# Decoder layer: where DVE splits a pair's score maxima within a step of the cross-attention loop

## The chip, the cores and the metric

The kernel runs on one core of a Trainium2 chip. Its time is the device time of one execution, in microseconds (us). Times below are medians of such executions, or belong to one profiled execution whose trace is read.

## The reference, cut to what matters

A pre-norm decoder layer over 32 sequences of 128 tokens with 128 features: linear self-attention, cross-attention to 77 context tokens, and a mixture of 16 experts with a shared expert. The part around the change is the cross-attention, with 16 heads of 8 features:

```
q, k, v = [exp(z), exp(-z)] for z = x . fm_w + fm_b     # 16 positive features per head
scores  = q . k / sqrt(128)                             # 128 queries x 77 keys, per head
attn    = softmax(scores)                               # over the 77 keys
x       = x + concat(attn . v) . fc_w + fc_b
```

## The kernel before, in words

The kernel goes through four phases: layer norms and self-attention; feature maps of the cross-attention; the cross-attention itself (phase 3); router and experts. Each engine has its own program, written out by hand in order, and the engines meet at semaphores only. The change lies in phase 3.

**Parts.** q and k are kept as three bf16 parts each. Their products are formed by one matmul over 96 rows (six products of parts, 16 features each). The parts lie in DRAM, and are loaded in groups of four sequences, into `qst` and `kst`, of which there are three buffers. A load of a group is twelve DMAs (L637, L638). For groups 2 to 7 POOL issues them, group 3 onwards as soon as PE has done all shifted scores of the group whose buffer it takes (L885).

**Two score passes.** For each sequence PE first forms the scores queries by keys (`scores`, L665), in three units of 6, 5 and 5 heads, four sequences ahead. DVE takes the negated maximum over the keys of each unit (`maxima`, L769). For each pair of sequences DVE splits the 128 x 32 maxima into three bf16 parts in `mpart` (`parts`, four instructions, L777 to L783, each of which waits for the one before). PE transposes them (`turn_shift`, L676), ACT copies the result out as `mT` (L835), and SP sends it in two DMAs into three further rows of `qst` (L646). The second pass (`shifted`, L691, four units of four heads per sequence) then yields keys by queries with the maximum already subtracted, ACT takes the exponential (L841), and PE multiplies with the values (`attend`, L702).

**Order of one step.** The loop runs over 32 sequences b. A step of PE is, in order: shifted unit 0 and scores unit 0 of b+4; in even b `turn_shift` of pair b/2+1; shifted unit 1 and the four `attend` of b-1; shifted unit 2 and scores unit 1; `turn_back(b-2)` (L720); shifted unit 3 and scores unit 2; `turn_values(b-1)` (L711); `project(b-2)` (L726). `turn_shift` waits for the last of the four part instructions, and for the residual addition of sequence b-3 (L675), because it shares a PSUM bank with it.

A step of DVE is: three maxima of b+4; the residual addition of b-2 (L800), which waits for `project(b-2)`; division of b-1 by the softmax sum (L790, L794), which waits for `turn_values(b-1)`; the layer norm statistics of b-2 (L803); and, in odd b, the parts of pair (b+4)/2 (rounded down). PE transposes them in step b+1, and needs their DMAs at the start of step b+3. A score unit may be written when the maximum of the unit two before it has been taken (L663).

Of the kernel before, what the change touches and what calls it, by code (L numbers as in the profile page):

```python
# [29 lines left out]
def decoder_layer(nc, t, out):  # L30
    B, S, D = t["x"].shape
# [6 lines left out]
    JP = 4  # L38
# [3 lines left out]
    JA = 2  # L42
# [10 lines left out]
    with ExitStack() as ctx:  # L53
# [104 lines left out]
        def wait_on_copy(v, semaphore, value):  # L158

            v.wait_ge(semaphore, value)  # L160
            v.tensor_copy(carrier[:], eps[:])
# [602 lines left out]
        def dve_phase3(v):  # L764
            def maxima(b, u):
                h0, h1 = UNITS[u]
                n = b * len(UNITS) + u
                v.wait_ge(s["ap"], n + 1)
                v.tensor_reduce(mx[:, b % JA, h0:h1], bank[n % 2][:, 0:(h1 - h0) * KEYS].rearrange("p (h k) -> p h k", k=KEYS),  # L769
                                AX.X, ALU.max, negate=True).then_inc(s["amax"], 1)  # L770

            def parts(g):

                v.wait_ge(s["amax"], (g + 1) * (3 * JA))
                if g > 0:
                    v.wait_ge(s["mTp"], g)
                v.tensor_copy(mpart[:, :, 0], mx[:]).then_inc(s["mhi"], 1)  # L777
                v.wait_ge(s["mhi"], g + 1)
                v.tensor_tensor(mres[:], mx[:], mpart[:, :, 0], ALU.subtract).then_inc(s["mres"], 1)
                v.wait_ge(s["mres"], g + 1)  # L780
                v.tensor_copy(mpart[:, :, 1], mres[:]).then_inc(s["mmid"], 1)
                v.wait_ge(s["mmid"], g + 1)
                v.tensor_tensor(mpart[:, :, 2], mres[:], mpart[:, :, 1], ALU.subtract).then_inc(s["mlo"], 1)  # L783

            def divide(b):
                v.wait_ge(s["tavp"], b + 1)
                if b > 0:
                    v.wait_ge(s["x2"], b)
                av = bank[6][:].rearrange("p (h w) -> p h w", w=32)
                v.reciprocal(rden[:], av[:, :, EX:EX + 1].rearrange("p h o -> p (h o)")).then_inc(s["rden"], 1)  # L790
                v.wait_ge(s["rden"], b + 1)
                if b > 0:
                    v.wait_ge(s["t2p"], b)
                v.tensor_tensor(avn[:], av[:, :, 0:EX], rden[:].rearrange("p (h o) -> p h o", o=1).broadcast_to([P, HEADS, EX]),  # L794
                                ALU.mult).then_inc(s["avn"], 1)

            def add_attention(b):
                v.wait_ge(s["xb2"], b + 1)
                v.wait_ge(s["fcp"], b + 1)
                v.tensor_tensor(xs[:, b], bank[7][:, FC], xs[:, b], ALU.add).then_inc(s["x2"], 1)  # L800

            def statistics(b):
                v.bn_stats(stats3[:, b], xs[:, b]).then_inc(s["stat3"], 1)  # L803

            v.wait_ge(s["ones_rows"], 1)
            for b in range(JP):
                for u in range(len(UNITS)):
                    maxima(b, u)
                if b % JA == JA - 1:
                    parts(b // JA)  # L810
            for b in range(B):
                for u in range(len(UNITS)):
                    if b + JP < B:
                        maxima(b + JP, u)
                if b >= 2:
                    add_attention(b - 2)
                if b >= 1:
                    divide(b - 1)
                if b >= 2:
                    statistics(b - 2)  # L820
                if b % JA == JA - 1 and b + JP < B:
                    parts((b + JP) // JA)
            add_attention(B - 2)
            divide(B - 1)
            statistics(B - 2)
            add_attention(B - 1)
            wait_on_copy(v, s["x2"], B)
            statistics(B - 1)
# [537 lines left out]
        @block.vector  # L1366
        def _(v):
            dve_phase0(v)
            dve_phase1(v)
            dve_phase2(v)  # L1370
            dve_phase3(v)
            dve_phase4(v)
# [59 lines left out]
```

## Time and profile before

| | |
|---|---|
| median of 3 runs | 582.62 us (581.94 to 584.21) |
| the profiled execution's own time | 582.8 us |
| its span, first to last instruction | 580.7 us |
| granted TensorE clock, mean | 0.877 |
| busy: PE, DVE, ACT, POOL | 449.3, 310.8, 270.4, 222.6 us |

The span is divided by engine; "idle before" is the time in which an engine had nothing to run, and the name behind it is what ended that time. PEclk is the share of full clock that TensorE was granted: 1.0 is 2.4 GHz and 0.5 is 1.2 GHz, and a stretch that holds both lies between them. Phase 3 is the stretch from about 200 to 397 us.

### The profile page before, as it was taken

What the parts mean: (1) busy time and instruction counts of PE and PEld (TensorE: products, weight loads), DVE (VectorE), ACT (ScalarE), POOL (GpSimd) and SP (SyncE); (2) the same over time, 40 slices, a digit from 0 to 9 for tenths busy, and PEclk for the clock granted to TensorE, in tenths of its full rate; (3) what the DMA queues carried; (4) which work ended last, traced back from release to release, by engine and by line L of the source; (5) the groups of instructions that cost most, each with busy time, mean ns of one, the idle gap of its engine ahead of it and who ended that gap; (6) DMA issues with size and microseconds to landing.
All of it is one profiled execution on the core that took longest, in us unless ns stands there. A gap on an engine that the chain in (4) does not pass through costs nothing.

```text
span 580.7 us, 11022 instructions
## 1 busy us (share of the span) xinstructions
PE 449.3 (77%) x3793; PEld 334.9 (58%) x3794; DVE 310.8 (54%) x890; ACT 270.4 (47%) x610; POOL 222.6 (38%) x293
## 2 busy tenths in 40 slices
PE   0378888777676568888788878895989996999960
PEld 0246666554443457777678767772455664777750
DVE  5477886633665954455555555336395322445433
ACT  0455565347776135555565555562564221333320
POOL 3124322175885473250550600002103773576650
PEclk9999999987888587777887787796999998999995
DMA  4750000003899672552743700000003212567829
GB/s 94 240 198 2 0 0 1 1 0 103 227 271 296 214 166 73 120 134 46 178 108 74 175 7 3 6 2 1 1 1 104 75 51 66 171 208 240 251 82 287
DMA packets 52984, 62.10 MB, mean 107 GB/s; under 512 B 8360, under 2 KB 49608, under 8 KB 51272
## 3 DMA queue, kind: packets, MB, share of 16 engines
q1 hardware_dynamic: 41160, 37.80, 22.4%
q0 software_dynamic: 4864, 20.43, 14.0%
q10 hardware_dynamic: 6912, 3.25, 2.3%
q8 instruction: 28, 0.46, 0.4%
q14 instruction: 20, 0.16, 0.1%
HBM read 40.34 MB, written 20.73 MB: 105 GB/s over the span
## 4 chain that ended last, share of the span: by engine, by line
PE 46%; DVE 15%; issue 10%; DMA 9%; ACT 8%; POOL 6%; SPq 5%; ACTq 1%; DVEq 0%; POOLq 0%
PE bank L702 6%; PE bank L691 5%; POOL sorted_in L1184 5%; DMA qst<-mT 5%; PE bank L726 3%; PE bank L665 3%; PE bank L1274 3%; PE bank L711 3%; PE bank L1275 2%; PE bank L413 2%; PE bank L720 2%; PE bank L1204 2%; PE bank L437 2%; DMA kparts<-kpart 1%; PE bank L400 1%
## 5 line engine op out<-in xcount | busy, mean ns | idle before, releaser
L841 ACT ACTIVATE prob<-bank 77x512 f32<-77x512 f32 x128 | 74.7, 594 | 51.6 <-PE bank L691 50.7
L769 DVE TENSOR_REDUCE mx<-bank 128x5 f32<-128x385 f32 (+1 forms) x96 | 55.4, 581 | 54.6 <-PE bank L665 52.8
L691 PE MATMUL bank<-qst,kst 99*77 99x128 bf16 x512 | 60.4, 252 | 10.5 <-DMA qst<-mT 10.3
L691 PEld LDWEIGHTS bank<-qst,kst 99*77 99x77 bf16 x512 | 47.2, 138 | 21.2 <-DMA qst<-mT 11.4
L1189 POOL DMA_INDIRECT routed<-t_y,t_no x48 | 46.5, 968 | 32.2 <-DVE t_y L1058 27.2
L637 POOL DMA_DIRECT2D qst<-qparts x36 | 17.9, 496 | 78.2 <-PE bank L691 77.9
L665 PE MATMUL bank<-kst,qst 96*128 96x77 bf16 x512 | 41.8, 228 | 7.6 <-DVE mx L769 4.3
L1184 POOL DMA_INDIRECT sorted_in<-h_rows,pos_s x32 | 31.1, 973 | 40.0 <-issue 40.0
L380 POOL TENSOR_TENSOR qkv<-qkv,rn 128x256 f32<-128x256 f32 x32 | 19.1, 630 | 63.3 <-DVE rn L298 63.3
L702 PE MATMUL bank<-prob,vals 77*17 77x128 f32 x1024 | 40.8, 309 | 0.0
L665 PEld LDWEIGHTS bank<-kst,qst 96*128 96x128 bf16 x512 | 33.1, 117 | 9.6 <-DVE mx L769 6.5
L1051 DVE TENSOR_TENSOR t_act<-bank,t_sg 128x128 f32<-128x128 f32 x48 | 14.0, 291 | 41.5 <-ACT t_sg L1143 41.5
L1139 ACT COPY t_hT<-bank 128x128 f32<-128x128 f32 x48 | 12.7, 265 | 49.3 <-PE bank L1265 43.4
L1215 PEld LDWEIGHTS bank<-sd,act 128*128 128x128 f32 x192 | 24.9, 191 | 15.4 <-issue 9.3
L952 DVE TENSOR_TENSOR act<-bank,s_g 128x512 f32<-128x512 f32 x24 | 16.5, 688 | 30.7 <-ACT s_g L1126 30.5
L332 ACT ACTIVATE xn<-xs,ln_bias,ln_rstd 128x128 f32<-128x128 f32 (+1 forms) x64 | 26.4, 482 | 11.4 <-DVE ln_bias L280 11.4
L1126 ACT ACTIVATE s_g<-bank 128x512 f32<-128x512 f32 x24 | 14.2, 597 | 36.5 <-PE bank L1226 36.5
L702 PEld LDWEIGHTS bank<-prob,vals 77*17 77x17 f32 x1024 | 28.2, 107 | 5.1 <-issue 0.6
L568 DVE TENSOR_TENSOR res_q<-qkv,qpart 128x512 f32<-128x512 f32 x16 | 14.1, 880 | 29.6 <-ACT qpart L543 29.6
L413 PE MATMUL bank<-wqkv,xnT 128*128 128x384 f32 x64 | 24.3, 526 | 6.8 <-ACT xnT L343 6.8
L392 PE MATMUL bank<-wqkv,ident_s 128*128 128x384 f32 x80 | 29.0, 494 | 0.0
L800 DVE TENSOR_TENSOR xs<-bank,xs 128x128 f32<-128x128 f32 x32 | 9.3, 291 | 35.5 <-PE bank L726 35.5
(179 smaller groups left out, 1100.8 us busy)
## 6 DMA issues: line engine op xcount, KB each, us to landing
qst<-qparts POOLq DMA_DIRECT2D x36, 256.0 KB, 5.9
t_w<-in_expert_w SPq DMA_DIRECT2D x48, 192.0 KB, 2.7
qparts<-qpart SPq DMA_DIRECT2D x16, 384.0 KB, 7.6
kst<-kparts POOLq DMA_DIRECT2D x36, 154.0 KB, 6.3
kparts<-kpart SPq DMA_DIRECT2D x16, 231.0 KB, 7.7
sorted_in<-fill SPq DMA_DIRECT2D x1, 3168.0 KB, 10.3
t_row<-sorted_in ACTq DMA_DIRECT2D x48, 66.0 KB, 2.5
qst<-qparts SPq DMA_DIRECT2D x12, 256.0 KB, 6.5
```

The source lines that it names most:

```text
L332: i = a.activation(dst[:, j], x_of(g, j), ACT.Identity, scale=ln_rstd[k][:, j:j + 1], bias=ln_bias[k][:, j:j + 1])
L380: p.tensor_tensor(qk, qk, r, ALU.mult).then_inc(s["qkn1"], 1)
L392: pe.matmul(bank[0][:, 0:3 * D], ident[:], wqkv[:], start=True, stop=True)
L413: pe.matmul(bank[1 + j][:, 0:3 * D], xnT[par][:, j * P:(j + 1) * P], wqkv[:], start=True, stop=True).then_inc(s["qkvp"], 1)
L665: i = pe.matmul(bank[n % 2][:, (h - h0) * KEYS:(h - h0 + 1) * KEYS], qst[r][0:ROWS, h, c * S:(c + 1) * S], kst[r][0:ROWS, h, c * KEYS:(c + ...
L691: i = pe.matmul(bank[2 + n % 2][0:KEYS, c * S:(c + 1) * S], kst[r][0:SHIFT_ROWS, h, t * KEYS:(t + 1) * KEYS], qst[r][0:SHIFT_ROWS, h, t * ...
L702: i = pe.matmul(bank[AV_BANK[b % 2]][32 * c:32 * c + EX + 1, u * P:(u + 1) * P], vals[:, b, 4 * u + c], prob[n % PROBS][:, c], start=True, ...
L769: v.tensor_reduce(mx[:, b % JA, h0:h1], bank[n % 2][:, 0:(h1 - h0) * KEYS].rearrange("p (h k) -> p h k", k=KEYS), AX.X, ALU.max, negate=Tr ...
L841: a.activation(prob[n % PROBS][:].rearrange("p c t -> p (c t)"), bank[2 + n % 2][0:KEYS], ACT.Exp, scale=SCORE_SCALE).then_inc(s["expd"], 1)
L1184: p.indirect_dma_start(out=sorted_in, out_offset=bass.IndirectOffsetOnAxis(ap=pos[:, b:b + 1].bitcast(U32), axis=0), in_=h_rows[:, b], in_ ...
L1189: p.indirect_dma_start(out=routed, out_offset=bass.IndirectOffsetOnAxis(ap=t_no[r][:].bitcast(U32), axis=0), in_=t_y[r][:], in_offset=None ...
L1215: i = pe.matmul(bank[BK_DOWN[par]][:, j * D:(j + 1) * D], act[c][:, j * P:(j + 1) * P], sd[:, c], start=(c == 0 and j == 0), stop=(c == CH ...
```

## The change

In every odd step DVE runs the four part instructions right behind the third maximum. The residual addition, the division and the statistics of that step come after them. Nothing else differs, no instruction and no wait is added or dropped.

```
                 for u in range(len(UNITS)):
                     if b + JP < B:
                         maxima(b + JP, u)
+                if b % JA == JA - 1 and b + JP < B:
+                    parts((b + JP) // JA)
                 if b >= 2:
                     add_attention(b - 2)
                 if b >= 1:
                     divide(b - 1)
                 if b >= 2:
                     statistics(b - 2)
-                if b % JA == JA - 1 and b + JP < B:
-                    parts((b + JP) // JA)
```

## Rows read from the trace of the kernel before

**Rows 1.** The page, chain that ended last: share of the span by engine.

```profile
PE 46%; DVE 15%; issue 10%; DMA 9%; ACT 8%; POOL 6%; SPq 5%; ACTq 1%; DVEq 0%; POOLq 0%
```

**Rows 2.** Waits of PE in 200:390: us in total, times, longest.

```profile
PE bank L676 <- DVE mpart L783: 18.0, 11, 2.1
PE bank L691 <- DMA qst<-mT: 10.3, 6, 4.7
```

**Rows 3.** Timeline, 300:326: start, length, engine, line, operands, [idle before it <- releaser].

```profile
320.81 1.21 DVE L769 TENSOR_REDUCE mx<-bank 128x5 f32<-128x385 f32 x2 [0.27 <-PE bank L665]
322.47 0.38 PE L665 MATMUL bank<-kst,qst 96*128 96x77 bf16 x6
322.52 0.29 DVE L800 TENSOR_TENSOR xs<-bank,xs 128x128 f32<-128x128 f32 x1 [0.50 <-PE bank L726]
323.74 0.23 DVE L777 CAST mpart<-mx 128x32 bf16<-128x32 f32 x1
324.48 0.19 DVE L783 TENSOR_TENSOR mpart<-mres_s,mpart 128x32 bf16<-128x32 f32 x1
324.73 0.26 PE L676 MATMUL bank<-ident_b,mpart 128*128 128x128 bf16 x1 [1.89 <-DVE mpart L783]
```

**Rows 4.** Timeline of DVE ahead of the loop, 196:230.

```profile
195.45 1.80 DVE L769 TENSOR_REDUCE mx<-bank 128x6 f32<-128x462 f32 x3
197.28 0.18 DVE L777 CAST mpart<-mx 128x32 bf16<-128x32 f32 x1
```

**Rows 5.** Timeline of POOL, 197:400: first issue of each load of a group.

```profile
206.07 0.72 POOL L637 DMA_DIRECT2D qst<-qparts  x1 [0.31 <-POOL kst L881]
...
227.92 0.52 POOL L637 DMA_DIRECT2D qst<-qparts  x1 [14.09 <-PE bank L691]
...
251.96 0.52 POOL L637 DMA_DIRECT2D qst<-qparts  x1 [16.58 <-PE bank L691]
...
276.04 0.52 POOL L637 DMA_DIRECT2D qst<-qparts  x1 [16.62 <-PE bank L691]
...
297.53 0.52 POOL L637 DMA_DIRECT2D qst<-qparts  x1 [14.03 <-PE bank L691]
...
321.54 0.52 POOL L637 DMA_DIRECT2D qst<-qparts  x1 [16.55 <-PE bank L691]
```

**Rows 6.** Timeline of SP's DMA queue, 204:209 and 255:257.

```profile
207.77 1.44 SPq L646 DMA_DIRECT2D qst<-mT  x2
...
255.72 1.44 SPq L646 DMA_DIRECT2D qst<-mT  x2
```

**Rows 7.** Timeline of PE: waits for a shift's DMA and for the parts.

```profile
216.92 0.65 PE L691 MATMUL bank<-qst,kst 99*77 99x128 bf16 x4 [4.71 <-DMA qst<-mT]
...
265.90 0.42 PE L691 MATMUL bank<-qst,kst 99*77 99x128 bf16 x4 [1.78 <-DMA qst<-mT]
...
290.40 0.42 PE L691 MATMUL bank<-qst,kst 99*77 99x128 bf16 x4 [1.67 <-DMA qst<-mT]
...
374.32 0.23 PE L676 MATMUL bank<-ident_b,mpart 128*128 128x128 bf16 x1 [2.00 <-DVE mpart L783]
```

**Rows 8.** Timeline of DVE, 265:400: residual additions.

```profile
288.83 0.29 DVE L800 TENSOR_TENSOR xs<-bank,xs 128x128 f32<-128x128 f32 x1 [0.42 <-PE bank L726]
...
298.51 0.29 DVE L800 TENSOR_TENSOR xs<-bank,xs 128x128 f32<-128x128 f32 x1 [0.50 <-PE bank L726]
...
346.52 0.29 DVE L800 TENSOR_TENSOR xs<-bank,xs 128x128 f32<-128x128 f32 x1 [0.50 <-PE bank L726]
...
372.21 0.29 DVE L800 TENSOR_TENSOR xs<-bank,xs 128x128 f32<-128x128 f32 x1 [0.51 <-PE bank L726]
...
378.80 0.29 DVE L800 TENSOR_TENSOR xs<-bank,xs 128x128 f32<-128x128 f32 x1 [4.53 <-PE bank L726]
```

**Rows 9.** Busy us of PE, PEld, DVE, ACT, POOL; PEclk, DMA share, GB/s.

```profile
291.50:301.50 10.00, 8.12 (x157) 7.17 (x153) 6.61 (x19) 6.33 (x15) 3.97 (x9) 0.97 0.30 77
...
349.60:356.20 6.60, 6.60 (x79) 5.79 (x82) 1.67 (x4) 3.11 (x6) 0.00 (x0) 0.55 0.02 4
```

More of the change, by code:

```diff
@@ L814, in dve_phase3 @@
                         maxima(b + JP, u)
+                if b % JA == JA - 1 and b + JP < B:
+                    parts((b + JP) // JA)
                 if b >= 2:
@@ L820, in dve_phase3 @@
                     statistics(b - 2)
-                if b % JA == JA - 1 and b + JP < B:
-                    parts((b + JP) // JA)
             add_attention(B - 2)
```

## The prediction

> **What bounds the kernel now.** I read the engines' shares of the chain first: TensorE has 46%, three times DVE's 15% [rows 1]. Then, for the phase of the change, who makes PE wait [rows 2]: in 200 to 390 us it waits 18.0 us in 11 places for the fourth part instruction (L783) and 10.3 us in 6 places for the shift's DMA. Third, the timeline of one place [rows 3]. The third maximum ends at 320.81 + 1.21 = 322.02; DVE then idles 0.50 us until the projection is there, adds (322.52), divides, takes statistics, and comes to the parts at 323.74. L783 ends at 324.67 and the transpose follows at 324.73. PE had ended its scores at 322.85 and idled 1.89 us. So in these steps PE waits for DVE's order of work, while the maxima that the parts need were there 1.7 us earlier.
>
> **The change, step by step.** Let T0 be the moment at which POOL begins to issue a group's load [rows 5]; a load cycle has two pairs, four steps.
>
> 1. Parts behind the maximum. Four instructions and their waits take 323.74 to 324.67 = 0.93 us [rows 3]; ahead of the loop a cast follows a maximum within 0.03 us (195.45 + 1.80 = 197.25, then 197.28) [rows 4]. So they run 322.05 to 322.98. Of this 0.50 us fill DVE's idle time and some 0.4 us push back addition, division and statistics.
>
> 2. The transpose. It also waits for the addition of that step (L675), which now ends last: 322.98 less the 0.08 to 0.1 by which neighbours overlap, plus 0.29, is 323.2, and with the 0.06 us from L783 to PE the transpose comes at 323.24 instead of 324.73. That is 1.49 us earlier; 0.4 us of PE's wait stay. An addition that waits longer for its projection has more idle time ahead, which hides the parts whole. The bounds of the gain at a place are nothing, as in the five of sixteen pairs that show no wait here, and the whole 1.9.
>
> 3. What is moved past. The division's result is needed by `turn_back` two units later, the next maximum by a score unit two later; both come 0.4 us late at most behind a transpose that is 1.49 us early. DVE's sum per pair is unchanged. I take nothing for it; if the cover failed it would cost 0.4 us per pair, 6 us over fourteen.
>
> 4. The shift's DMA, half of the places. There the load of T0 is being issued at the same time. T0 to shift issue is 255.72 - 251.96 = 3.76 us, and PE resumes at 265.90, T0 + 13.94, having waited 1.78 us [rows 5 to 7]. One place shows an earlier shift: issued 207.77 - 206.07 = 1.70 us behind T0, PE resumes at 216.92, T0 + 10.85 [rows 5 to 7]. So 2.06 us earlier to the queue is 3.1 us earlier landed: a shift lets pass what POOL had issued before it, and the load drains slower than POOL issues it. With the change the issue is at T0 + 2.27 and by that line PE resumes at T0 + 10.85 + 0.57 x 1.5 = T0 + 11.7. Ends: 10.85, and 13.95 if the landing goes by the end of the load. I take 11.7, nearest the earlier row.
>
> The Trainium skill's page "DMA: Bandwidth & Descriptors" (Queues, rings and completion order) says each DMA engine takes turns between its queues packet by packet. By that, what is ahead in POOL's queue would not matter and the delay would be the same from issue; the row at 206.07, with its landing closer to its issue (9.15 against 10.18 us), speaks a little against it. This is a rival below.
>
> 5. PE reaches that shift at: transpose T0 + 1.7, plus a pair at full clock. A pair without a wait takes 298.51 - 288.83 = 9.68 less the DMA wait of 1.67 = 8.0 us [rows 7, 8], and the first shifted unit starts 0.6 us ahead of the transpose's place: T0 + 9.1. So the DMA ends last there, and PE waits 2.6 us instead of about 1.8.
>
> 6. From this resumption to the next T0: 10.14 us (265.90 to 276.04), 7.13 (290.40 to 297.53) and, after the wait of 4.71 us, 11.0 (216.92 to 227.92) [rows 5, 7]. The short one ran at full clock (0.97 granted over 291.5 to 301.5), which stretches after a wait mostly do not [rows 9]. For a wait of 2.6 us I take 10.4. The new cycle is 11.7 + 10.4 = 22.1 us. The five that it replaces are 24.04, 24.08, 21.49, 24.01 [rows 5] and from the addition at 322.52 to that at 346.52 24.0 [rows 3, 8]: 117.6 us. Five of 22.1 are 110.5. Gain 7.1.
>
> 7. The tail, with no load. The two pairs from 346.52 to 372.21 take 25.69 us, 12.85 each [rows 8], and each holds one wait of about 2 us as at 374.32 [rows 7]. But they are 4.8 us longer than a full-clock pair, 2.0 of it by the wait and 2.8 by the clock: behind the wait PE ran at 1.2 GHz for most of the stretch (0.55 granted over 349.6 to 356.2, PE busy all of it) [rows 9]. With 0.4 us of idle time in its place I expect the clock to stay at 2.4 GHz, as in 291.5 to 301.5, where PE idled 1.9 us of 10 [rows 9]: 8.0 + 0.4 = 8.4 us a pair, 16.8 for two, gain 8.9. The stretch 372.21 to 378.80, 6.59 us with the last wait [rows 8], gives 1.6 of the wait and some 0.4 of clock: 2.0. Together 10.9. If the clock falls as before, three waits give 3 x 1.6 = 4.8.
>
> The Trainium skill's page "TensorE: Matmul & The Clock Gate" (Part 1) holds that the half rate is the default and sustained activity lifts it; by this rule waiting costs twice, as rows 9 show, and the same rule works against point 6, where the remaining wait is gathered in one place.
>
> **Sum.** 7.1 + 10.9 = 18.0 us. The profiled execution took 582.8 us (span 580.7), 0.2 above the median 582.62. 582.8 - 18.0 = 564.8; I forecast 565. What follows phase 3 waits for its last addition and moves along.
>
> **Rivals.**
>
> A, the forecast: 565. 45%.
>
> B, the queues take turns, so that the shift's delay counted from its issue is the same wherever it is issued, 10.2 us: PE resumes at T0 + 12.5, cycle 22.9, five are 114.5, gain 3.1; with the tail 568.8. For it: five shifts issued at the same distance from T0 cannot tell it from A. 14%. (The Trainium skill's rule of turns, named in step 4, stands behind this one.)
>
> C, the clock falls in the tail all the same: 7.1 + 4.8 = 11.9, so 570.9. For it: in half-clock stretches the remaining 0.4 us may still come beside other small gaps. Against it: rows 9. 14%.
>
> D, the shift lands only when the load is through, T0 + 13.95. Then PE waits 4.8 us, as at 216.92, followed by 11.0: a cycle of 25.0, five are 125, a loss of 7.4; with the tail's gain 579.3. For it: the resumptions lie at 13.94 and 14.36 behind T0 [rows 5, 7]. Against it: 10.85 in the first load, which is as large. 13%.
>
> E, slower: D's place, and the long wait there keeps PE at half clock until the next load, 12.5 us instead of 11.0. The cycle is 26.5, five are 132.5, a loss of 14.9 against 10.9 gained: 586.8. It decides from a cycle above (117.6 + 10.9) / 5 = 25.7. Against it: 11.0 after the longest wait seen. 4%.
>
> F, the change does not do what it says: the transpose waits for the addition, and if parts and addition end no earlier than before, nothing moves: 582.6. That needs DVE to have no idle time ahead of the addition, against 0.50 us in rows 3 and 0.42 to 0.51 in rows 8. 5%.
>
> The rest, 5%, is better than A: landing at T0 + 10.9 and 10.1 behind it, a cycle of 21.0, gain 12.6 + 10.9: 559.
>
> **Range and chances.** 558 to 576 leaves out D, E, F and a little below: some 20%. A difference of 0.5% (2.9 us) is about what a measurement here tells from none. Faster: A, B, C, the rest and two thirds of D: 0.87. Same: the rest of D and F: 0.09. Slower: 0.04.
>
> **What would show it.** PE's total wait for L783 near zero, and waits of about 0.4 us for the addition (L800) at some ten transposes; DVE's cast directly behind a maximum; six waits for the shift's DMA, the later five of 2 to 3 us, ending 11 to 12.5 us behind T0; T0 to T0 about 22; additions of even steps in the tail 8.4 us apart, at PEclk near 1.0. Waits of nearly 5 us for the DMA would speak for D; a PEclk of 0.55 in the tail for C. A wait of PE for `avn` (L794) or a maximum would show step 3 wrong.

## The result

The kernel after takes 549.75 us (median of 10 executions, 539.66 to 560.66), beside 584.75 us (581.94 to 588.95, 10 executions) for the kernel before in the same runs. The medians are 35.0 us or 6% apart. The ratio given with an interval, 0.929 (0.922 to 0.936) here, is formed in this document from those executions alone that lie within 1.5% of the fastest of their kernel, so it can be lower than the quotient of the medians. The forecast was 565 us with a range of 558 to 576, so the gain is about twice the one forecast. Measured again on two other occasions the same kernel gave 559.09 us (552.01 to 570.79) and 555.35 us (543.93 to 561.48), 27 and 30 us below the kernel before of the same runs.

The new kernel's executions lie 21 us apart where those of before lay 7 us apart. The profiled execution was the slowest of its kind, 564.89 us (span 563.1, granted clock 0.904), and is read with that in mind: its waits at the transposes come again in two further traces of the kernel, the sum of its times does not.

Who makes PE wait in 200 to 380 us, after (us in total, times, longest), against [rows 2]:

```profile
PE bank L691 <- DMA qst<-mT: 18.1, 6, 4.7
PE bank L676 <- DVE xs L800: 3.4, 8, 0.6
```

The wait for the parts is gone, 18.0 us in 11 places. In its place stand 3.4 us in 8 places for the residual addition (L800). The wait for the shift's DMA has grown from 10.3 to 18.1 us, in as many places.

The timeline of one place after, start and length, which answers [rows 3]:

```profile
315.98 1.21 DVE L769 TENSOR_REDUCE mx<-bank 128x5 f32<-128x385 f32 x2 [0.98 <-PE bank L665]
317.65 0.38 PE L665 MATMUL bank<-kst,qst 96*128 96x77 bf16 x6
317.22 0.18 DVE L777 CAST mpart<-mx 128x32 bf16<-128x32 f32 x1
317.88 0.19 DVE L783 TENSOR_TENSOR mpart<-mres_s,mpart 128x32 bf16<-128x32 f32 x1
317.99 0.28 DVE L800 TENSOR_TENSOR xs<-bank,xs 128x128 f32<-128x128 f32 x1
318.42 0.22 PE L676 MATMUL bank<-ident_b,mpart 128*128 128x128 bf16 x1 [0.39 <-DVE xs L800]
```

DVE comes out of the third maximum at 317.19 and casts at 317.22. The parts end at 318.07, the addition at 318.27, the transpose runs at 318.42 after 0.39 us of PE's idle time, where before it was 1.89. DVE has no idle time ahead of the addition any more.

POOL's first issue of each load after (T0), which answers [rows 5]:

```profile
229.34 0.53 POOL L637 DMA_DIRECT2D qst<-qparts  x1 [12.26 <-PE bank L691]
...
253.14 0.53 POOL L637 DMA_DIRECT2D qst<-qparts  x1 [16.30 <-PE bank L691]
...
270.66 0.53 POOL L637 DMA_DIRECT2D qst<-qparts  x1 [10.03 <-PE bank L691]
...
295.89 0.53 POOL L637 DMA_DIRECT2D qst<-qparts  x1 [17.75 <-PE bank L691]
...
316.70 0.52 POOL L637 DMA_DIRECT2D qst<-qparts  x1 [13.30 <-PE bank L691]
```

And PE, where it resumes with the shift that went out beside each of these loads, which answers [rows 7]:

```profile
243.24 0.65 PE L691 MATMUL bank<-qst,kst 99*77 99x128 bf16 x4 [4.74 <-DMA qst<-mT]
...
263.62 0.42 PE L691 MATMUL bank<-qst,kst 99*77 99x128 bf16 x4 [1.33 <-DMA qst<-mT]
...
284.64 0.65 PE L691 MATMUL bank<-qst,kst 99*77 99x128 bf16 x4 [4.65 <-DMA qst<-mT]
...
306.61 0.42 PE L691 MATMUL bank<-qst,kst 99*77 99x128 bf16 x4 [1.56 <-DMA qst<-mT]
...
327.71 0.42 PE L691 MATMUL bank<-qst,kst 99*77 99x128 bf16 x4 [1.84 <-DMA qst<-mT]
```

PE resumes 13.9, 10.5, 14.0, 10.7 and 11.0 us behind T0. Where PE waits for a shift, the moment at which it resumes is called the landing below. The waits were 4.7, 1.3, 4.7, 1.6 and 1.8 us, so it had reached the place 9.1 to 9.3 us behind T0 each time. From T0 to T0 it takes 23.8, 17.5, 25.2 and 20.8 us, and the fifth cycle, from transpose to transpose (318.42 to 339.52), 21.1: 108.5 us in place of 117.6.

Residual additions in the stretch with no load, after, which answers [rows 8]:

```profile
339.09 0.28 DVE L800 TENSOR_TENSOR xs<-bank,xs 128x128 f32<-128x128 f32 x1
...
347.36 0.28 DVE L800 TENSOR_TENSOR xs<-bank,xs 128x128 f32<-128x128 f32 x1
...
355.64 0.28 DVE L800 TENSOR_TENSOR xs<-bank,xs 128x128 f32<-128x128 f32 x1
```

8.27 and 8.28 us a pair, where before it was 12.85. Three stretches by engine, columns as in [rows 9] (length, busy time of PE, PEld, DVE, ACT, POOL, then the granted clock):

```profile
253.14:270.66 17.52, 15.79 (x301) 14.08 (x299) 12.72 (x37) 12.14 (x28) 7.48 (x16) 1.00 0.63 149
270.66:295.89 25.23, 20.10 (x301) 17.55 (x300) 12.72 (x37) 12.64 (x27) 7.47 (x16) 0.80 0.45 104
339.10:355.60 16.50, 15.57 (x293) 13.91 (x292) 12.57 (x37) 12.27 (x27) 0.00 (x0) 1.00 0.02 5
```

The second cycle, whose shift lands early, runs at 1.00 throughout and takes 17.5 us; the third, with a late landing, runs at 0.80 on average and takes 25.2 us with the same work on DVE (12.72 us both). The tail runs at 1.00.

An early landing alone does not keep the clock. From the resumption to the next T0, behind the early landings of the second and of the fourth cycle:

```profile
263.62:270.66 7.04, 7.04 (x144) 6.39 (x145) 4.48 (x12) 5.38 (x13) 0.00 (x0) 1.00 0.22 45
306.61:316.70 10.09, 10.09 (x144) 9.04 (x145) 4.24 (x11) 5.76 (x12) 0.00 (x0) 0.66 0.13 29
```

PE is busy all of both stretches with the same 144 matmuls. At a granted clock of 1.00 they take 7.04 us, at 0.66 they take 10.09.

### The profile page after: what moved, and what is told of

It reads as the page before. It is cut to its first block, busy times and chain, and to the rows that moved or that the text cites. A ratio compares the mean times of both kernels' runs of the same rounds, so it can differ in the third digit from the quotient of the medians.

```text
span 563.1 us, 11022 instructions
## 1 busy us (share of the span) xinstructions
PE 438.3 (78%) x3793; PEld 322.8 (57%) x3794; DVE 311.8 (55%) x890; ACT 268.5 (48%) x610; POOL 222.5 (40%) x293
## 3 DMA queue, kind: packets, MB, share of 16 engines
q1 hardware_dynamic: 41160, 37.80, 23.5%
q0 software_dynamic: 4864, 20.43, 14.2%
## 4 chain that ended last, share of the span: by engine, by line
PE 43%; DMA 14%; DVE 13%; issue 9%; ACT 8%; POOL 6%; SPq 5%; ACTq 1%; DVEq 0%; POOLq 0%
DMA qst<-mT 9%; POOL sorted_in L1184 5%; PE bank L702 4%; PE bank L691 4%; PE bank L1274 3%; PE bank L413 3%; PE bank L665 2%; PE bank L1275 2%; PE bank L392 2%; PE bank L726 2%; DMA qparts<-qpart 2%; DVE mx L769 2%; PE bank L437 2%; PE bank L1204 2%; PE bank L400 1%
## 5 line engine op out<-in xcount | busy, mean ns | idle before, releaser
L769 DVE TENSOR_REDUCE mx<-bank 128x5 f32<-128x385 f32 (+1 forms) x96 | 55.4, 581 | 43.8 <-PE bank L665 41.4
L691 PE MATMUL bank<-qst,kst 99*77 99x128 bf16 x512 | 55.6, 237 | 18.3 <-DMA qst<-mT 18.1
L691 PEld LDWEIGHTS bank<-qst,kst 99*77 99x77 bf16 x512 | 42.6, 127 | 27.8 <-DMA qst<-mT 19.3
L380 POOL TENSOR_TENSOR qkv<-qkv,rn 128x256 f32<-128x256 f32 x32 | 19.2, 632 | 67.0 <-DVE rn L298 67.0
L637 POOL DMA_DIRECT2D qst<-qparts x36 | 17.9, 498 | 69.9 <-PE bank L691 69.6
L665 PE MATMUL bank<-kst,qst 96*128 96x77 bf16 x512 | 38.6, 216 | 7.7 <-DVE mx L769 3.9
L702 PE MATMUL bank<-prob,vals 77*17 77x128 f32 x1024 | 38.8, 298 | 0.0
L665 PEld LDWEIGHTS bank<-kst,qst 96*128 96x128 bf16 x512 | 29.9, 109 | 9.7 <-DVE mx L769 6.1
L952 DVE TENSOR_TENSOR act<-bank,s_g 128x512 f32<-128x512 f32 x24 | 16.5, 688 | 32.3 <-ACT s_g L1126 32.2
L1215 PEld LDWEIGHTS bank<-sd,act 128*128 128x128 f32 x192 | 25.0, 192 | 15.9 <-issue 10.1
L1126 ACT ACTIVATE s_g<-bank 128x512 f32<-128x512 f32 x24 | 14.2, 597 | 38.2 <-PE bank L1226 38.2
L413 PE MATMUL bank<-wqkv,xnT 128*128 128x384 f32 x64 | 27.4, 580 | 6.4 <-ACT xnT L343 6.4
L332 ACT ACTIVATE xn<-xs,ln_bias,ln_rstd 128x128 f32<-128x128 f32 (+1 forms) x64 | 26.4, 482 | 11.4 <-DVE ln_bias L280 11.4
L1215 PE MATMUL bank<-sd,act 128*128 128x128 f32 x192 | 25.7, 277 | 3.1 <-DVE act L952 3.1
## 6 DMA issues: line engine op xcount, KB each, us to landing
sorted_in<-fill SPq DMA_DIRECT2D x1, 3168.0 KB, 10.4
```

The costliest lines, as they stand in the source:

```text
L332: i = a.activation(dst[:, j], x_of(g, j), ACT.Identity, scale=ln_rstd[k][:, j:j + 1], bias=ln_bias[k][:, j:j + 1])
L380: p.tensor_tensor(qk, qk, r, ALU.mult).then_inc(s["qkn1"], 1)
L413: pe.matmul(bank[1 + j][:, 0:3 * D], xnT[par][:, j * P:(j + 1) * P], wqkv[:], start=True, stop=True).then_inc(s["qkvp"], 1)
L665: i = pe.matmul(bank[n % 2][:, (h - h0) * KEYS:(h - h0 + 1) * KEYS], qst[r][0:ROWS, h, c * S:(c + 1) * S], kst[r][0:ROWS, h, c * KEYS:(c + ...
L691: i = pe.matmul(bank[2 + n % 2][0:KEYS, c * S:(c + 1) * S], kst[r][0:SHIFT_ROWS, h, t * KEYS:(t + 1) * KEYS], qst[r][0:SHIFT_ROWS, h, t * ...
L702: i = pe.matmul(bank[AV_BANK[b % 2]][32 * c:32 * c + EX + 1, u * P:(u + 1) * P], vals[:, b, 4 * u + c], prob[n % PROBS][:, c], start=True, ...
```

## The experiments

All times are medians; each ratio is against the kernel before of the same runs (585.39 to 587.31 us).

**The changed kernel again, twice.** No edit.

> The changed kernel once more, for a second trace of it. In its first trace five shifts were issued 2.26 us behind T0 (the first issue of a load) and PE resumed at T0 + 13.9 twice and at T0 + 10.5 to 11.0 three times; the load cycle was 17.5 us where the shift came early and the clock stayed up, 20.8 and 21.1 where it came early and the clock fell, 23.8 and 25.2 where it came late. Theory 1 (the landing decides, and it falls differently in each execution): in a trace of an execution near 548 us most of the five land before T0 + 11.1, at least two cycles are below 18.5 us, the tail pairs stay at 8.3 us. Rival 2 (the executions differ in phases 1, 2 and 4 only): the five cycles sum to 108 us as in the first trace, and the difference is found outside phase 3.

Measured: 559.09 us, ratio 0.952 (0.946 to 0.958); the trace is of an execution of 556.44 us. Landings 10.8, 10.6, 11.0, 13.7 and 13.8 us behind T0, and the cycles 17.8, 19.2, 18.0, 23.5 and 23.7 us, 102.2 in sum. PE's resumption behind the first and the fourth T0 (227.63 and 282.63):

```profile
238.42 0.42 PE L691 MATMUL bank<-qst,kst 99*77 99x128 bf16 x4 [1.64 <-DMA qst<-mT]
...
296.30 0.65 PE L691 MATMUL bank<-qst,kst 99*77 99x128 bf16 x4 [4.52 <-DMA qst<-mT]
```

> The changed kernel a third time, for five more landings of a shift issued 2.26 us behind T0 and for its median beside another run of the kernel before. So far landings were 13.9, 10.5, 14.0, 10.7, 11.0 and 10.8, 10.6, 11.0, 13.7, 13.8 us behind T0. Theory 1 (landing falls by chance to one of two ends): again a mix, two or three of the five below 11.1, and early ones followed by a next T0 17.5 to 21 us after the last, late ones by 23 to 25 us; median 548 to 560. Rival 2 (the place in the run decides, such as the second and fourth cycle): the same cycles late as in one of the first two traces.

Measured: 555.35 us, ratio 0.931 (0.926 to 0.936); trace of an execution of 560.43 us. Landings 14.0, 13.4, 10.6, 14.0 and 12.9 us behind T0, cycles 24.4, 23.5, 17.6, 24.1 and 23.1 us. PE's resumption behind T0s of 247.23 and 270.75 in this trace:

```profile
260.63 0.42 PE L691 MATMUL bank<-qst,kst 99*77 99x128 bf16 x4 [4.25 <-DMA qst<-mT]
...
281.31 0.42 PE L691 MATMUL bank<-qst,kst 99*77 99x128 bf16 x4 [0.93 <-DMA qst<-mT]
```

So theory 1 holds in its core: the landing falls differently in each execution, by nothing that these traces name. Of fifteen shifts, fourteen issued at the same 2.26 us behind T0 and one at 2.67, seven landed at 10.5 to 11.0 us and eight at 12.9 to 14.0, in other places of each trace. Early ones were followed by the next T0 17.5 to 21.1 us after the last one, late ones by 23.1 to 25.2. Two or three early ones were expected in the third trace, and there was one. Most of the difference between these executions lies in phase 3: from POOL's first load to the last addition the traces of before, after, again and third take 189.7, 167.1, 159.6 and 164.6 us, and the rest of the span 391.0, 396.0, 395.0 and 394.0. Over the twelve traces of this case the rest is 391.0 to 396.0 us, 391.0 to 394.7 in the old order and 391.5 to 396.0 in the new. It moves by 5 us and hardly with the order.

**Late loads, new order.** POOL begins a load only behind the copied shift of that step:

```
                 if group >= NBUF:
                     p.wait_ge(s["bp"], (group - 2) * (2 * 4 * JA))
+                    p.wait_ge(s["mT"], 2 * group - 2)
```

> The changed kernel, and POOL begins the load of groups 3 to 7 only when the shift of that step has been copied out (a wait for mT), so that the shift's DMAs go out in front of the load's. Nothing else changed. Theory 1 (the shift behind the load is what is left of the bound): the first shift of a pair then needs about 3 us, no wait of PE for it in four of five places, a cycle of two pairs of 8.3 us each = 16.6 us, five are 83 instead of 108.5 in the first trace of the changed kernel: 536 to 545 us, and executions within 4 us of each other. Rival 2 (the load itself is too late then: it starts 2.2 us later and must be there four steps on, 16.6 us): PE waits for the load (parts_in) ahead of a score unit, each cycle is 18 us or more, 545 to 555. Rival 3 (the DMA wait was hidden in the clock and gives nothing): 548 to 552 like the changed kernel.

Measured: 544.0 us (542.11 to 545.38), ratio 0.929 (0.925 to 0.933). Executions within 3.3 us of each other, cycles of 17.4 us one like the other, no wait for a shift's DMA but the very first. A whole cycle by engine:

```profile
246.34:263.75 17.41, 15.84 (x308) 14.14 (x301) 13.48 (x37) 12.33 (x27) 7.44 (x16) 1.00 0.65 150
```

The clock is 1.00 throughout. Theory 1 holds; rival 2 shows at the edge, if it is that, as one wait of 1.7 us ahead of a score unit in the last cycle, whose releaser the profile does not name. The cycle is 17.4 and not 16.6 us, because one of the two transposes waits longer than the other:

```profile
237.01 0.22 PE L676 MATMUL bank<-ident_b,mpart 128*128 128x128 bf16 x1 [1.25 <-DVE xs L800]
...
245.29 0.22 PE L676 MATMUL bank<-ident_b,mpart 128*128 128x128 bf16 x1 [0.41 <-DVE xs L800]
```

What holds it up is the matter of the experiment after the next.

**Late loads, old order.** The same edit to the kernel before.

> The kernel before, its order of DVE's work unchanged, with POOL's loads waiting for the copied shift (mT) as in the changed kernel with late loads (544 us). Theory 1 (the change acts through the wait for the parts and through where the shift falls in the load; each is needed for the clock): the DMA waits vanish, but each transpose then waits some 1.9 us for the parts and the clock falls behind it as in the tail of before, 12.6 us a pair, cycles of 23 to 25.5 us: 578 to 592 us, so late loads bring the old order little or nothing. Rival 2 (the DMA wait alone was the loss): cycles of 18 to 20 us, 560 us or below with the old order.

Measured: 585.42 us (583.37 to 588.7), ratio 0.999 (0.996 to 1.001). The wait for the shift is gone here too, and nothing is won by it. The two transposes of a cycle, and the cycle by engine:

```profile
257.29 0.23 PE L676 MATMUL bank<-ident_b,mpart 128*128 128x128 bf16 x1 [1.79 <-DVE mpart L783]
...
268.50 0.23 PE L676 MATMUL bank<-ident_b,mpart 128*128 128x128 bf16 x1 [1.79 <-DVE mpart L783]
```

```profile
258.35:282.31 23.96, 20.38 (x308) 18.28 (x300) 12.63 (x36) 12.96 (x27) 7.45 (x16) 0.79 0.49 109
```

Each transpose waits 1.79 us for the parts, the clock averages 0.79, and the cycle is 23.96 us, the same as with the DMA waits of before. Theory 1 holds. What PE no longer waits for the DMA it waits elsewhere at the lower clock.

**Late loads, new order, bias additions out of the way.** POOL's four bias additions of a group go behind the next pair's shift:

```
+                if group >= NBUF:
+                    p.wait_ge(s["mT"], 2 * group - 1)
                 for b in range((group - 2) * JP + JA, min((group - 1) * JP + JA, B)):
                     add_bias(b)
```

> The changed kernel with late loads, and POOL's four bias additions per group (1.69 us) moved behind the next pair's copied shift. With late loads they ran from 234.71 to 236.40 us, beside DVE's parts: the first cast took 0.67 us instead of 0.16 to 0.23, the four parts 1.70 instead of 0.93 us, and PE waited 1.25 instead of 0.40 us there, once per cycle. Theory 1 (POOL's additions slow DVE's small operations beside them): that wait falls to 0.4 us, five cycles gain 0.85 us each, 4 us: 538 to 541 us. Rival 2 (the cast was late for another reason, as the load's packets): the wait stays 1.25, 542 to 545 us.

Measured: 540.69 us (538.51 to 541.29), ratio 0.922 (0.918 to 0.925), the fastest of all. With late loads alone, POOL's additions and DVE's first part instruction at the longer wait:

```profile
234.71 1.69 POOL L873 TENSOR_TENSOR xs<-xs,fcb 128x128 f32<-128x128 f32 x4
```

```profile
234.96 0.67 DVE L777 CAST mpart<-mx 128x32 bf16<-128x32 f32 x1
```

And with the additions moved, the cast, the last part instruction and the transpose at the same place:

```profile
237.08 0.18 DVE L777 CAST mpart<-mx 128x32 bf16<-128x32 f32 x1
237.74 0.19 DVE L783 TENSOR_TENSOR mpart<-mres_s,mpart 128x32 bf16<-128x32 f32 x1
```

```profile
238.28 0.22 PE L676 MATMUL bank<-ident_b,mpart 128*128 128x128 bf16 x1 [0.40 <-DVE xs L800]
```

The cast is back at 0.18 us, the parts take 0.85 us in all instead of 1.70, and the wait is 0.40 instead of 1.25 us. With late loads alone the four part instructions took 0.67, 0.38, 0.36 and 0.19 us: the fourth began at 236.47, behind the end of the additions at 236.40, and had its usual length. The load is in flight beside the parts in both kernels (T0 228.94 and 231.05), so its packets are not the cause. Theory 1 holds; the additions of POOL stretched small operations of DVE beside them.

**Old order, PE kept busy.** Ahead of the wait for the parts, from pair 3 on (cut; in front of them PE also waits for the exponential that frees the bank):

```
+                for _ in range(24):     # 128x128 weights, 64 columns, overwritten by the next unit
+                    pe.matmul(bank[2 + at % 2][:, 0:S // 2], ident_b[:], ident_b[:, 0:S // 2], start=True, stop=True)
                 pe.wait_ge(s["mlo"], g + 1)
```

> The kernel before with 24 small bf16 matmuls (128x128 weights, 64 columns, into the bank that the next shifted unit overwrites) ahead of the wait for the parts in every turn_shift from pair 3 on. They run about 1.4 us, inside the wait of 1.9 us; no order and no wait of the kernel is changed. Theory 1 (the wait costs twice, by its length and by the half clock behind it): the wait falls to about 0.5 us, the clock stays at 2.4 GHz in the tail, a tail pair takes 8.0 + 1.9 = 9.9 us instead of 12.85, three of these save 8 us, and the cycles some 1 to 2 us each: 565 to 573 us. Rival 2 (the clock falls for another reason than this wait): no pair shorter, 582 to 586 us, PEclk in the tail at 0.55 behind each transpose.

Measured: 578.72 us (574.85 to 583.59), ratio 0.988 (0.984 to 0.992). In the tail, where no load runs, the 24 small matmuls and the transpose behind them, and the clock there:

```profile
350.03 0.86 PE L674 MATMUL bank<-ident_b 128*128 128x64 bf16 x24
352.33 0.23 PE L684 MATMUL bank<-ident_b,mpart 128*128 128x128 bf16 x1 [1.44 <-DVE mpart L791]
```

```profile
352.00:358.00 6.00, 5.67 (x121) 5.03 (x121) 3.61 (x10) 4.04 (x9) 0.00 (x0) 1.00 0.03 7
```

The clock is 1.00 and a pair takes 10.03 us (additions of 349.86 and 359.89) where it was 12.85, as theory 1 has it (9.9). But the whole gains 7 us, not the 12 to 20 that 565 to 573 us would have been. At the shift's DMA:

```profile
263.68 0.42 PE L699 MATMUL bank<-qst,kst 99*77 99x128 bf16 x4 [3.60 <-DMA qst<-mT]
...
288.64 0.65 PE L699 MATMUL bank<-qst,kst 99*77 99x128 bf16 x4 [3.52 <-DMA qst<-mT]
```

PE now comes to this place 10.6 us behind T0 and the shift still lands 14.2 us behind it (T0 249.44 and 274.48), the wait is 3.5 us instead of 1.8, and from T0 to T0 it takes 22.9, 25.0, 26.4 and 25.0 us, three of four more than the 24.0 of before; the granted clock is 0.59 over 289.0 to 300.8 us, behind the resumption at 288.64. With a late landing, a faster PE buys a longer wait and half clock behind it. Theory 1 is right for the clock in the tail and missed this.

**Old order, late loads, PE kept busy.** Both edits together.

> The kernel before, with late loads and with the 24 small matmuls ahead of the wait for the parts: old order, no DMA wait, the clock kept. With late loads alone the old order stood at 585.4 us (a cycle of 23.96 us: waits of 1.79 us and half clock behind every second one). Theory 1 (the change's 41 us are waits of 1.5 us times fourteen, about 20 us, and the clock that comes with them for the rest): a pair is 10.0 us as in the tail of the kernel with the small matmuls alone, a cycle 20.0 us, five gain 20 us and the tail 8: 555 to 560 us, 11 to 16 above the new order with late loads (544). Rival 2 (the clock would have held anyway, the order is all): 580 to 586 us.

Measured: 558.62 us (555.82 to 561.95), ratio 0.954 (0.950 to 0.959). Transpose and cycle:

```profile
259.32 0.23 PE L684 MATMUL bank<-ident_b,mpart 128*128 128x128 bf16 x1 [1.09 <-DVE mpart L791]
```

```profile
250.70:270.06 19.36, 17.19 (x356) 15.54 (x348) 12.63 (x36) 12.35 (x27) 7.46 (x16) 1.00 0.60 136
```

Clock 1.00, cycle 19.36 us. This closes a ladder in which no shift is waited for: old order 585.4 us; the same with the clock kept 558.6; new order 544.0. Of 41.4 us, 26.8 are clock and 14.6 are the waits themselves; the three medians are of three occasions, whose kernels before lay at 587.31, 585.39 and 586.12 us. The second figure can be followed in the cycle: 19.36 - 17.41 = 1.95 us. From its last score unit to the transpose PE spends 0.86 us in small matmuls and waits 1.09 us, 1.95 at each of two transposes, against 0.40 and 1.25 us in the new order, 2.25 less in all. Five cycles are 9.8 us; the rest lies beside the first load and in the tail. Theory 1 gave 11 to 16 us for this step, and holds.

**Half of the move.** Addition first, then parts, then division and statistics; shown against the kernel before, where the two lines with `parts` stood at the end.

```
                 if b >= 2:
                     add_attention(b - 2)
+                if b % JA == JA - 1 and b + JP < B:
+                    parts((b + JP) // JA)
                 if b >= 1:
                     divide(b - 1)
```

> Order in odd steps: third maximum, residual addition, parts, division, statistics. The parts stay ahead of division and statistics only. By the rows of before the parts follow the addition: 322.81 + 0.93 = 323.7, so the transpose comes 1.0 us earlier than before (T0 + 2.2), PE keeps a wait of about 0.85 us, the shift is issued at T0 + 2.7. Theory 1 (landing and clock): tail pairs of 8.0 + 0.85 = 8.9 us at a high clock; the shift lands some 0.7 us later or more often only at the load's end, so 555 to 568 us. Rival 2 (only the waits count, clock and landing nothing): 14 x 0.45 = 6 us above the changed kernel, about 556. Rival 3 (half the benefit needs the whole move): the wait of 0.85 us is enough to let the clock fall, tail pairs of 11 us or more, over 570.

Measured: 570.44 us (564.06 to 575.95), ratio 0.973 (0.968 to 0.978). PE's waits, 200 to 380 us:

```profile
PE bank L691 <- DMA qst<-mT: 18.0, 6, 4.5
PE bank L676 <- DVE mpart L783: 6.9, 9, 1.0
```

The transposes wait 0.77 us, near the 0.85 expected, and the tail pairs are 8.67 us, so the clock held. The shift is issued 2.66 us behind T0 and landed 14.1, 11.5, 12.3, 13.7 and 10.7 us behind it. It is 11.4 us above the changed kernel of the same runs, so rival 2, with 6 us, is too small. The median lies two microseconds above the window of theory 1 and is in the one of rival 3, but tail pairs of 8.67 us at full clock rule out the mechanism of rival 3. Where the 11.4 us come from is not shown: this trace is of the fastest execution, and its five cycles, 107.4 us in sum, lie within the 102.2 to 112.7 of the changed kernel. Two of its landings, 11.5 and 12.3, fall between the two groups seen at 2.26 us.

**Two queues.** The pair's second shift DMA is issued by ACT behind its copy instead of by SP (cut; SP's loop keeps the first).

```
                 a.copy(mT[g % 2][:], bank[7][:, MT].bitcast(BF16)).then_inc(s["mT"], 1)
+                a.wait_ge(s["mT"], g + 1)
+                a.dma_start(qst[r][ROWS:SHIFT_ROWS, :, c * S:(c + 1) * S],
+                            mT[g % 2][at:at + PARTS * HEADS]).then_inc(m_in[r], 16)     # c, at: second sequence
```

> The changed kernel with the shift of the second sequence of each pair issued by ACT on its own DMA queue, right behind the copy, instead of by SP 0.7 us after the first. Theory 1 (the second of SP's two DMAs is the late one, it is dealt out in pieces between the load's packets): with both at T0 + 2.3 the landing moves to T0 + 8.6 to 10.5 in most cycles, near PE's arrival at T0 + 9.15, cycles of 17 to 18 us where the clock stays: 543 to 552 us. Rival 2 (each engine hands out small pieces beside the load whatever the queue): landings stay between 10.5 and 13.9, median like the changed kernel, 549 to 560. ACT pays the issue: up to 0.7 us per pair if it were on the path, 11 us at most.

Measured: 549.43 us (545.14 to 561.36), ratio 0.935 (0.929 to 0.941). ACT's issue, and PE's wait for the shifts in the whole phase:

```profile
237.56 0.73 ACTq L839 DMA_DIRECT2D qst<-mT  x1
```

```profile
PE bank L691 <- DMA qst<-mT: 4.2, 4, 1.7
```

In this trace no landing of five is late: one before PE came, which was 9.6 us behind T0, four at 10.3 to 11.2 us. The wait falls from 16 to 20 us to 4.2. The issue costs ACT 0.73 us, which makes the tail pair 8.63 instead of 8.28 us, 5 us over the phase. Half of theory 1: no late end in one trace, and four of five landings not earlier than 10.3. No changed kernel ran beside it, so the median, within the range of both theories, decides nothing. One execution in six still took 561 us; whether a late landing remained there is not seen. ACT also sends the second DMA earlier, 2.26 us behind T0 where SP sent it at 3.00, so the other queue and the earlier issue are not told apart.

**PE kept busy ahead of the shift's wait.** 20 of the small matmuls in front of it, new order.

> The changed kernel with 20 small bf16 matmuls ahead of the wait for the shift's DMA in pairs 1, 3, 5, 7, 9 and 11; they run some 0.7 to 1.2 us while PE would wait from T0 + 9.15 to the landing at T0 + 10.5 to 13.9. Theory 1 (the clock behind this wait is what makes cycles of 20 to 21 us out of 17.5): where the landing is early PE's wait is some 0.6 us, the clock stays, the cycle is 17.5 to 18 us; late landings remain as they are. Median 4 to 8 us below the changed kernel of the same chip, spread still above 8 us. Rival 2 (only the landing counts): no change within 2 us.

Measured: 550.96 us (541.84 to 557.64), beside 587.31 us. No changed kernel ran beside it (549.75 to 559.09 us elsewhere), so the median decides nothing. The trace does in part. The 20 matmuls and the resumption behind T0 = 227.48:

```profile
236.46 0.75 PE L683 MATMUL bank<-ident_b 128*128 128x64 bf16 x20
238.12 0.42 PE L699 MATMUL bank<-qst,kst 99*77 99x128 bf16 x4 [0.91 <-DMA qst<-mT]
```

Four early landings (10.2 to 11.0 us behind T0) make cycles of 18.0, 17.3, 18.3 and 17.8 us, where the untouched kernel had 17.5 to 21.1 with such landings; the one late landing (12.9) made a cycle of 23.0. It fits theory 1 and does not prove it.

## Why the prediction was wrong

**Steps 1 and 2, parts and transpose: right.** The cast follows the maximum within 0.03 us, the parts and the addition behind them end such that 0.39 us of wait stay (0.4 forecast), the transpose comes 1.71 us behind T0 instead of 3.20 (231.05 - 229.34): 1.49 us, as worked out.

**Step 3, nothing for what is moved past: right.** PE waits 1.1 us in two places for the division, in the last steps of the phase, as before, and 0.9 us once for a maximum, ahead of the loop and as before.

**Step 4, the shift's landing at T0 + 11.7: wrong, in form more than in size.** It took two landings for points on a line and read one value off it. At one and the same issue distance of 2.26 us the shift lands at 10.5 to 11.0 or at 12.9 to 14.0 us, and none of the fifteen lands near 11.7. The waits forecast at 2 to 3 us were 0.9 to 1.8 or 3.8 to 4.8. The direction was right: beside the first load, whose shift goes out at other distances, eleven traces have landings of 6.3 to 8.7 us at distances of 0.6 to 1.6 us, and of 10.1 to 10.9 at 1.7 to 2.0. At 3.76 us, the place of the old order, it landed late in all ten cases seen (five of before, five with PE kept busy, 13.6 to 14.4). The mean of the fifteen is 12.3, not far from 11.7, but a mean is no cycle here: what follows the two ends is different. Rival B had a constant delay from issue. Measured delays from issue are 8.2 to 11.7 us at a distance of 2.26, and 5.7 to 9.2 beside the first load, so it falls too. The Trainium skill's page "DMA: Bandwidth & Descriptors" (Queues, rings and completion order) says that each DMA engine takes turns between its queues packet by packet. These delays speak against reading a constant delay out of it, not against the turns themselves.

**Step 5, PE at the place at T0 + 9.1: right** (9.15 to 9.17 in eleven of fifteen cycles, up to 9.9 in the others).

**Step 6, 10.4 us from the resumption to the next T0: the term that made the error.** It was held for a constant with the clock down. Behind the seven early landings of the three traces it is 7.0 us four times (263.62 to 270.66 is one), at full clock, 8.6 once and 10.1 twice; behind the eight late ones 9.8 to 11.3. The row of 7.13 us at full clock stood in the text, and was set aside as the exception. An early landing and a kept clock make the cycle 17.5 us; five of them are 87.5 us, 30 less than the 117.6 of before, and with the tail's 11 that is 582.8 - 30 - 11 = 542, near the fastest execution measured (539.66). Five late ones at some 23.9 us make 119.5, and 574 in all (slowest measured 570.79). The medians of 550 to 559 lie between. The sum had 110.5 us for the five; the traces had 108.5, 102.2 and 112.7, in executions of 564.9, 556.4 and 560.4 us. That executions not traced ran at 540 to 550 by more early landings is worked out from these, and was not seen in a trace of this kernel. Two near relatives show it: with two queues the five cycles sum to 92.8 us in an execution of 545.92, and with PE kept busy ahead of the shift's wait to 94.3 in one of 548.26.

**Step 7, the tail: right.** 8.28 us a pair (8.4), clock 1.00. From the addition at 339.09 to that at 359.78 it takes 20.7 us, five steps; before, the same five from 346.52 to 378.80 took 32.3. The gain is 11.6 us, 10.9 forecast.

**The profiled execution** gained 17.9 us against that of before (582.8 to 564.89), 18.0 by my sum. That agreement is partly luck: the trace of after is its kernel's slowest, and its part outside phase 3 is 5 us longer, its stretch from the first load to the last addition 22.7 us shorter.

**Rivals.** B's delay falls with the scatter. C did not come. D's landing at about T0 + 13.95 came true in half of the cycles. E, the long wait that keeps the clock down, was seen in the old order with PE kept busy, where cycles grew to 25 and 26.4 us. None of the rivals had the cycle of 17.5 us; the best case had 21.0 and 5%. The range stopped at 558 because step 6 was let vary upward and, downward, to 10.1 us only, not to the shortest row in hand.

What stays open: what decides, at one issue distance, between an early and a late landing. In the one trace of two queues none was late, and there the second DMA also went out 0.74 us earlier. Open too is what decides, behind an early landing, whether the clock stays: waits of 0.93, 1.07, 1.33 and 1.64 us left it at 1.00, and waits of 1.44, 1.56 and 1.84 us were followed by 0.80, 0.66 and 0.66.

## What to carry to other kernels

When a short wait of PE is removed, price the clock behind it separately and let that term vary to its full-clock row. With late loads it was 26.8 of 41.4 us, two thirds of what the new order gains there. A wait left elsewhere can keep that gain away: with the old order, removing the DMA's wait gave nothing and keeping PE busy in the parts' wait gave 1%, both together 4.6%. A small transfer that the path needs should go out ahead of a bulk load and not some microseconds behind its start; a single wait put on the load gave 544 us with 3 us of spread, near the fastest executions without it. Where the executions of a kernel spread, one trace is a draw from a mixture, and a range must hold both ends.

## What the runs showed of the hardware

A shift of two DMAs of 12 KB, issued 2.26 us behind the start of a load of 2.46 MB on another queue, lands 8.2 to 11.7 us after its issue, and when issued 3.76 us behind, 9.8 to 10.6. Beside the first load, issued 0.6 to 2.0 us behind its start, it lands 5.7 to 9.2 us after its issue. With its first DMA issued 0.5 us ahead of the load and its second 0.2 us behind its start, it was never waited for in the four kernels with late loads. With the bias additions moved as well, the pair's next shift, issued 7.6 us behind the start of the load, was waited for twice in five, for 0.5 and 0.7 us.

DVE's cast of 128 x 32 took 0.67 us beside POOL's additions and 0.18 us without. The Trainium skill's page "SBUF — State Buffer" (SBUF: two separate sides) states that DVE and GpSimd share a port pair which one operation holds for its whole length. The rows agree in that three part instructions of DVE were stretched while POOL's additions ran and the fourth, behind their end, was not; that the port pair is the cause is not shown.

The same 144 matmuls took 7.04 us at a granted clock of 1.00 and 10.09 us at 0.66. An idle stretch of 0.4 us per pair left the granted clock at 1.00. One of 0.8 to 1.0 us, in the tail of the half move, did too (1.00 over 331 to 357 us). 1.79 us at each of two transposes came with a cycle's mean of 0.79; with 0.86 us of small matmuls in the same place and 1.09 us of idle time it was 1.00.
